# A shorter parameter chain, a regrouped first chunk, and eight buffers for re-read weights in a state-space and ternary feed-forward kernel

### What does this kernel compute?

```python
def attn(x, log_A, B_param, C_param, D_param, log_dt, gamma, beta, W_out, b_out):
    xn = layernorm(x) * gamma + beta
    dt = exp(log_dt)
    dA = exp(-exp(log_A) * dt[:, None]);  dB = B_param * dt[:, None]
    h = dA * h + dB * u[..., None]                 # a scan over time
    y = einsum('dn,bdn->bd', C_param, h) + D_param * u
    return x + einsum('btd,ed->bte', y, W_out) + b_out
def ternary(w):
    scale = max(mean(abs(w)), 1e-8)
    return clip(round(w / scale), -1, 1)
def ffn(x, W1, b1, W2, b2):
    return gelu(x @ ternary(W1).T + b1) @ ternary(W2).T + b2
xn = layernorm(x)
out = x + attn(xn, ...) + ffn(xn, ...)             # FF = 4096
```

### Which lines change?

Front end: the D row times the gamma row is formed in the two-partition row tile (`rD`) and broadcast straight from it; gamma comes to all partitions by a DMA issued from ScalarE's queue; a dummy Exp is issued first on ScalarE; log_A has its own semaphore and its Exp stands ahead of that of log_dt; the `keep_warm` matmuls are gone. First chunk: the 48 moment matmuls are split into 24 ahead of `ssm_local(0)` and 24 behind it; VectorE makes the second chunk's products (`make_u(1)`) before it works on the moments; k runs in the order 0, 1, D, 2, 3. Re-read of W1: eight buffers in place of four (four more on the area of W_out's weights, free after the last `wout`), loads in the order 0, 1, 3, 4, 2, 5, 6, 7, 8, and all of them ahead of the first loads of W2 for its mean.

```diff
@@ SyncE
-                for dst, o in ((lA, 0), (lB, 512), (lC, 1024)):
+                sy.dma_start(lA[:, :], abc_in.ap()[:, 0:512]).then_inc(d_lA, 16)
+                for dst, o in ((lB, 512), (lC, 1024)):
...
                     elif n == 3:
                         sy.wait_ge(s_ssm, M)
+                    elif n < 8:
+                        sy.wait_ge(s_wout, M)
                     else:
-                        sy.wait_ge(s_q1, NRES + n - 4 + 1)
-                    sy.dma_start(g2[n % 4][:, :],
-                                 w1_in.ap()[NRES + n, :, :]).then_inc(d_g2[n % 4], 16)
+                        sy.wait_ge(s_q1, NRES + 1)
+                    sy.dma_start(g2[n % 8][:, :],
+                                 w1_in.ap()[NRES + n, :, :]).then_inc(d_g2[n % 8], 16)
...
-                for n in range(6):
+                for n in (0, 1, 3, 4, 2, 5, 6, 7, 8):
                     load_w1_again(n)
-                for n in range(6, NP - NRES):
-                    load_w2_sum(n - 6)
-                    load_w1_again(n)
-                for i in range(NP - NRES - 6, NP):
+                for i in range(NP):
                     load_w2_sum(i)
@@ ScalarE
+                for r in range(2):
+                    ac.dma_start(gh[64 * r:64 * r + 64, :],
+                                 bc_row(rows_in, r * RWID + 512, 64, 512)).then_inc(d_gh, 16)
+                ac.dma_start(par[:, :], par_in.ap()).then_inc(d_par, 16)
                 ac.wait_ge(s_cst, 1)
+                ac.activation(dump[:, 0:1], cst[:, 0:1], AF.Exp)
+                ac.wait_ge(d_lA, 16)
+                ac.activation(lA[:, :], lA[:, :], AF.Exp).then_inc(s_exp, 1)
                 ac.wait_ge(s_row, 1)
-                ac.activation(dte[:, :], pY[:, 0:512], AF.Exp)
-                ac.wait_ge(d_abc, 48)
-                ac.activation(lA[:, :], lA[:, :], AF.Exp).then_inc(s_exp, 1)
-                ac.wait_ge(s_row, 2)
-                ac.activation(gh[:, :], pQ[:, 0:512], AF.Copy, bias=0.0,
-                              scale=1.0).then_inc(s_gh, 1)
+                ac.activation(dte[:, :], pY[:, 0:512], AF.Exp).then_inc(s_exp, 1)
...
-                        if done < NP and b * NF + f == 22 + 3 * done:
+                        if done < NP and b * NF + f == 24 + 3 * done:
                             abs2(done)
@@ VectorE
-                dv.wait_ge(s_exp, 1)
-                dv.wait_ge(d_abc, 48)
+                dv.wait_ge(d_rows, 16)
+                dv.tensor_tensor(rD[0:2, :], rows[0:2, 512:1024], rows[0:2, 1024:1536],
+                                 ALU.mult).then_inc(s_rD, 1)
+                dv.wait_ge(s_exp, 2)
+                dv.wait_ge(d_abc, 32)
+                dv.tensor_tensor(lB[:, :], lB[:, :], dte[:, :], ALU.mult)
                 dv.tensor_tensor(lA[:, :], lA[:, :], dte[:, :], ALU.mult)
-                dv.tensor_tensor(lB[:, :], lB[:, :], dte[:, :], ALU.mult)
-                dv.wait_ge(s_gh, 1)
-                dv.wait_ge(s_row, 3)
-                dv.tensor_tensor(wgD[:, :], gh[:, :], pQ[:, 512:1024],
-                                 ALU.mult).then_inc(s_wgD, 1)
...
                 make_u(0)
+                power(4)
+                dv.drain()
+                power(5)
                 stats(2)
-                dv.wait_ge(s_mom, 1)
+                stats(3)
+                dv.drain()
+                aggregate(1)
+                make_u(1)
+                finish_pair(1)
+                dv.wait_ge(s_mom, NKX)
@@ TensorE
-                def keep_warm(n):
-                    for _ in range(n):
-                        te.matmul(pX[:, 0:128], onesf[:, :], onesf[:, :], start=True, stop=True)
-                te.wait_ge(s_cst, 1)
-                keep_warm(5)
                 te.wait_ge(d_rows, 16)
-                for i, dst in enumerate((pY[:, 0:512], pQ[:, 0:512], pQ[:, 512:1024])):
-                    te.matmul(dst, rows[0:2, 1536:1664], rows[0:2, i * 512:(i + 1) * 512],
-                              start=True, stop=True).then_inc(s_row, 1)
-                keep_warm(6)
+                te.matmul(pY[:, 0:512], rows[0:2, 1536:1664], rows[0:2, 0:512],
+                          start=True, stop=True).then_inc(s_row, 1)
+                te.wait_ge(s_rD, 1)
+                for hf in range(2):
+                    inst = te.matmul(pW[:, hf * 512:(hf + 1) * 512],
+                                     rows[0:2, 1664 + hf * 128:1792 + hf * 128], rD[0:2, :],
+                                     start=True, stop=True)
+                inst.then_inc(s_bc, 1)
                 te.wait_ge(d_cC, 16)
-                te.wait_ge(s_wgD, 1)
-                bc_pair(pW, wgD, 256)
...
                 transpose_x(0)
-                for k in range(NKX):
+                moment(0)
+                moment(1)
+                moment(2)
                 te.wait_ge(s_gm, NU + 1)
                 te.wait_ge(d_we, 32)
                 for c in range(M):
...
                     ssm_local(c)
                     if c == 0:
+                        transpose_x(1)
+                        moment(3)
+                        moment(4)
+                        moment(5)
                         transpose_V(0)
-                        transpose_x(1)
                         chunk_Q(0)
```

More of the change, by code:

```diff
@@ L38 @@
               for p in STREAM_SLOT}
+RWID = 3 * 512 + 3 * 128
+K_ORDER = [0, 1, NU] + list(range(2, NU))
 BC_ORDER = [NU] + list(range(NU))
@@ L71, in _host_constants @@
     c["cWE"] = cWE.astype(np.float32)
-    cC = np.zeros((128, 4 * 128 + 2))
+    cC = np.zeros((128, 2 * 128 + 2))
     for hf in range(2):
         cC[64 * hf:64 * hf + 64, hf * 128:(hf + 1) * 128] = 1.0
-        cC[64 * hf, (2 + hf) * 128:(3 + hf) * 128] = 1.0
-        cC[64 * hf:64 * hf + 64, 512 + hf] = 1.0
+        cC[64 * hf:64 * hf + 64, 256 + hf] = 1.0
     c["cC"] = cC.astype(np.float32)
@@ L90, in build_nc @@
     abc_in = din("abc", [128, 3 * 512])
-    rows_in = din("rows", [2, 3 * 512 + 128])
+    rows_in = din("rows", [2, RWID])
     par_in = din("par", [128, NF + 24])
@@ L100, in build_nc @@
     cWE_in = din("cWE", [NV, M * 128])
-    cC_in = din("cC", [128, 514])
+    cC_in = din("cC", [128, 258])
     cID_in = din("cID", [128, 128])
@@ L142, in build_nc @@
           at("rwC", 2048, F32, a_XT + 16384)]
-    g2 = [at(f"g2_{i}", 2048, F32, a_H2 + 8192 * i) for i in range(4)]
+    g2 = [at(f"g2_{i}", 2048, F32, (a_H2 if i < 4 else a_H1) + 8192 * (i % 4))
+          for i in range(8)]
     p2 = [at("p2_0", 2048, F32, a_XT), at("p2_1", 2048, F32, a_R),
@@ L171, in build_nc @@
     lG = at("lG", 512, F32, a_W2Q + 8192)
-    wgD = at("wgD", 512, F32, a_W2Q + 10240)
+    rD = at("rD", 512, F32, a_W2Q + 10240)
     wk = [at(f"wk{k}", 512, F32, a_W2Q + 12288 + 2048 * k) for k in range(NKX)]
@@ L175, in build_nc @@
     gh = at("gh", 512, F32, a_XT + 2048)
-    rows = at("rows", 3 * 512 + 128, F32, a_XT + 6144)
-    cC = at("cCs", 514, F32, a_XT + 12800)
+    rows = at("rows", RWID, F32, a_XT + 6144)
+    cC = at("cCs", 258, F32, a_XT + 14336)
     xr = [at(f"xr{i}", D, F32, a_XT + 8192 * i) for i in range(2)]
@@ L211, in build_nc @@
     onesf = small("onesf", 128)
-    dump = small("dump", 1)
+    dump = small("dump", 2)
     tb = small("tb", 128)
@@ L240, in build_nc @@
         d_cC = sem("d_cC")
+        d_lA = sem("d_lA")
         d_abc = sem("d_abc")
+        d_gh = sem("d_gh")
         d_x = [sem(f"d_x{i}") for i in range(4)]
@@ L244, in build_nc @@
         d_par = sem("d_par")
+        d_tab = sem("d_tab")
         d_cid = sem("d_cid")
@@ L250, in build_nc @@
         d_rw = [sem(f"d_rw{i}") for i in range(3)]
-        d_g2 = [sem(f"d_g2_{i}") for i in range(4)]
+        d_g2 = [sem(f"d_g2_{i}") for i in range(8)]
         d_p2 = [sem(f"d_p2_{i}") for i in range(3)]
@@ L264, in build_nc @@
         s_exp = sem("s_exp")
-        s_gh = sem("s_gh")
         s_w = sem("s_w")
-        s_wgD = sem("s_wgD")
+        s_rD = sem("s_rD")
         s_wg = sem("s_wg")
@@ L322, in load_w1_sum @@
                         if p == 3:
-                            sy.wait_ge(s_mom, 1)
+                            sy.wait_ge(s_mom, NKX)
                         sy.dma_start(kr[p - 3][:, :], src).then_inc(d_kr[p - 3], 16)
@@ L423, in _ @@
                 gp.dma_start(cID[:, :], cID_in.ap()).then_inc(d_cid, 16)
-                gp.dma_start(par[:, :], par_in.ap()).then_inc(d_par, 16)
-                gp.dma_start(cQ[:, :], cQ_in.ap()).then_inc(d_par, 16)
-                gp.dma_start(PF[:, :], cP_in.ap()).then_inc(d_par, 16)
+                gp.dma_start(cQ[:, :], cQ_in.ap()).then_inc(d_tab, 16)
+                gp.dma_start(PF[:, :], cP_in.ap()).then_inc(d_tab, 16)
                 gp.wait_ge(s_zero, 1)
@@ L444, in _ @@
             def _(ac):
+                for r in range(2):
+                    ac.dma_start(gh[64 * r:64 * r + 64, :],
+                                 bc_row(rows_in, r * RWID + 512, 64, 512)).then_inc(d_gh, 16)
```

(92 more changed lines are left out.)

### Where does the old version spend its time?

One profiled execution on the slowest core, in us unless ns is written; L12 is line 12 of the kernel. 1 busy time (PEld: TensorE's weight loads), 2 busy tenths in 40 slices (PEclk: granted clock), 3 DMA queues, 4 the chain that ended last, 5 costly groups with the idle time before them and its releaser, 6 DMA issues.

```text
span 609.9 us, 9123 instructions; the slowest of 8 cores (603.2 to 609.9 us)
## 1 busy us (share of the span) xinstructions
PE 590.2 (97%) x3499; PEld 309.1 (51%) x3514; DVE 269.4 (44%) x439; ACT 232.7 (38%) x300; POOL 18.6 (3%) x34
## 2 busy tenths in 40 slices
PE   8969999999999789999999999999999999999998
PEld 5657777776444334444444444444444444444445
DVE  4768778873998400000089871022333222222232
ACT  2547899888443657776344433100000000000000
POOL 6000000000000000000000000000000000000000
PEclk9879999999999989999999999999999999999999
DMA  8976999959339966670228973022333332332231
GB/s 222 191 241 194 302 291 282 300 173 343 129 120 287 325 248 208 206 254 24 4 70 264 304 217 112 1 104 103 104 119 131 138 129 104 105 103 104 104 103 70
DMA packets 21758, 104.22 MB, mean 171 GB/s; under 512 B 2730, under 2 KB 3130, under 8 KB 14804
## 3 DMA queue, kind: packets, MB, share of 16 engines
q1 hardware_dynamic: 18436, 92.36, 47.4%
q0 software_dynamic: 3280, 11.28, 6.2%
HBM read 89.21 MB, written 16.78 MB: 174 GB/s over the span
## 4 chain that ended last, share of the span: by engine, by line
PE 84%; DMA 5%; DVE 4%; DVEq 3%; ACT 2%; issue 1%; ACTq 0%; SPq 0%; POOLq 0%
PE pX L978 10%; PE pY L978 9%; PE pQ L978 9%; PE pW L978 8%; PE pW L959 8%; PE pY L959 7%; PE pQ L959 7%; PE pX L959 7%; PE pW L884 7%; PE pY L862 5%; DMA g<-w 3%; DVEq L761 3%; DVE w1q L759 2%; DMA scr_yw<-yws 2%; PE pQ L915 1%
## 5 line engine op out<-in xcount | busy, mean ns | idle before, releaser
L959 PE MATMUL pW<-xT,w1q 128*128 128x512 bf16 x256 | 59.5, 387 | 3.8 <-DVE w1q L762 3.8
L978 PE MATMUL pX<-w2q,h 128*128 128x512 fp8e4 (+1 forms) x288 | 59.6, 367 | 0.0
L959 PE MATMUL pY<-xT,w1q 128*128 128x512 bf16 x256 | 57.9, 379 | 1.3 <-DVE w1q L762 1.3
L959 PE MATMUL pX<-xT,w1q 128*128 128x512 bf16 x256 | 57.9, 379 | 0.0
L959 PE MATMUL pQ<-xT,w1q 128*128 128x512 bf16 x256 | 57.9, 379 | 0.0
L884 PE MATMUL pW<-woT,yT 128*128 128x512 bf16 x241 | 54.6, 379 | 2.7 <-ACT yws L528 1.8
L978 PE MATMUL pQ<-w2q,h 128*128 128x512 fp8e4 x256 | 55.9, 379 | 0.0
L978 PE MATMUL pY<-w2q,h 128*128 128x512 fp8e4 x256 | 55.9, 379 | 0.0
L978 PE MATMUL pW<-w2q,h 128*128 128x512 fp8e4 (+1 forms) x256 | 52.5, 366 | 0.0
L690 DVE TENSOR_TENSOR u<-xn,gm 128x1024 bf16<-128x1024 bf16 x80 | 49.5, 683 | 1.6 <-ACT xn L479 1.4
L978 PEld LDWEIGHTS pX<-w2q,h 128*128 128x128 bf16 x288 | 28.2, 98 | 30.5
(11 more groups left out here) (129 smaller groups left out, 589.8 us busy)
## 6 DMA issues: line engine op xcount, KB each, us to landing
kr<-w SPq DMA_DIRECT2D x20, 1024.0 KB, 10.4
p<-w SPq DMA_DIRECT2D x13, 1024.0 KB, 7.3
g<-w SPq DMA_DIRECT2D x9, 1024.0 KB, 11.3
gx<-x SPq DMA_DIRECT2D x16, 512.0 KB, 6.7
scr_yw<-yws POOLq DMA_DIRECT2D x16, 512.0 KB, 7.6
xr<-x SPq DMA_DIRECT2D x16, 512.0 KB, 4.8
yr<-scr_yw SPq DMA_DIRECT2D x16, 512.0 KB, 5.6
out<-osb SPq DMA_DIRECT2D x15, 512.0 KB, 3.0
```

The costliest lines, as they stand in the source:

```text
L959: inst = te.matmul(pA[n % 8], w1q8[:, f * 1024 + k * 128:f * 1024 + (k + 1) * 128], x3[:, k, :, :], start=(k == 0), stop=(k == 7))
L978: inst = te.matmul(out_psum(e, n, cs), h[b][:, f * BT + tk * 128:f * BT + (tk + 1) * 128], w2q8[:, f * 1024 + cs.start:f * 1024 + cs.stop] ...
```

### What were the times without the change?

| | |
|---|---|
| median of 3 runs | 609.89 us (609.15 to 610.35) |
| time of the profiled execution | 611.8 us |
| its span, slowest core (core 0) | 609.9 us |
| spans of cores 0 to 7 | 609.9, 606.1, 606.3, 603.2, 605.9, 606.2, 603.6, 608.9 us |
| TensorE (PE) busy | 590.2 us, 97% |
| VectorE (DVE), ScalarE (ACT) busy | 269.4 us (44%), 232.7 us (38%) |
| DMA moved | 104.22 MB, mean 171 GB/s |

### Faster or slower?

Change in run time: -1.4%.

The kernel takes 601.62 us (601.34 to 602.07, 4 runs) against 610.12 us before: 8.5 us less, ratio 0.9857, 95% interval 0.9832 to 0.9883. The forecast was 597.5 us, in a range of 593.5 to 602 us.

What follows compares the result with a forecast made beforehand. TensorE, busy for nearly the whole span, was taken to bound the kernel, so only its idle or slowed stretches could give time. Sum: 609.9 - 7 (late stall) - 5.5 (front) = 597.4 us; predicted 597.5 us, range 593.5 to 602 us.

Steps and rivals of the forecast that it cites:

- late stall: First block of the first product: TensorE's 3.8 + 1.3 us wait for quantised W1 and 1.85 us of slowed matmuls go, about 7 us.
- earlier front: Kernel start up to the second local SSM: shorter parameter chain and regrouped first-chunk work give 5 to 6 us.
- shorter parameter chain: Start: a 1.28 us ScalarE table load and a 0.7 us VectorE product leave; first powers' pair near 10 us, not 15.09.
- some 15 us ahead of its use: Re-read of W1: with eight buffers and W2 behind, the last part should land some 15 us before its use.
- three reasons for the late landing: Last re-read part of W1: issued only after a buffer is free, shares the queue with W2 loads, takes 19.46 us to land.
- base of the sum: The 609.9 us from which the prediction subtracted its two gains.
- second local SSM: End of the front: its start was to move from 44.3 to about 38 or 39 us.
- slow pace: First float32 pairs on TensorE without warm-up matmuls: one or two lose 1.7 us each against 1.88 us at the fast pace.
- half of the moments and those products: First chunk: half of 8.96 us of moments goes behind the first local SSM, second chunk's products under them; 3.2 us wait goes.
- keep their pace: Chunks after the front: paced by TensorE at 7.0 us each; if that stays, all 5 to 6 us are kept.

### Why was the prediction right in direction and range, and 4 us too low?

The prediction gave 597.5 us by two terms, 7 us from the end of a late stall and 5 to 6 us from an earlier front, taken from 609.9 us. The measured time is 601.62 us against 610.12.

**The main cause: TensorE no longer waits for re-read W1, and the first chunks run about 3 us earlier.** The nine parts of W1 that are loaded a second time now have eight buffers in place of four and go ahead of the loads of W2; and the work around the first chunk is regrouped. With the re-read alone changed the kernel took 605.51 us, 4.65 us less than before, and with everything but the re-read 606.5 us, 3.7 us less. Together that is 8.3 of the 8.5 us: two independent gains, each shown alone. The second comes from the regrouping and not from the shorter parameter chain: with the new re-read and the old chain in both, the regrouping took the kernel from 605.51 to 600.9 us.

**Late stall: the mechanism right, the size that of one core.** TensorE waited for the last re-read part of W1, which was issued late and landed late. The prediction added the waits of 3.8 and 1.3 us and the 1.85 us by which the group of matmuls behind the stall was slow. From the first `mm1` (the first product of the feed-forward part) to the end the slowest core got 7.0 us shorter, as forecast. But this size belongs to one core in one execution. The wait was 1.8 to 5.1 us by core, 2.99 us on the mean, and that execution took 611.8 us where the median is 610.1. Over the timed runs the re-read alone gave 4.65 us, and on the mean of the cores the stretch from the first `mm1` to the end got 4.7 us shorter. The profile had the sign of it, a spread of 603.2 to 609.9 us between cores that do the same work; what removes a stall of such a kind gives most in the executions in which it was longest.

That the last part would land some 15 us ahead of its use held as well: on core 0 it was 13.5 us. The prediction named three reasons for the late landing (a buffer that had to come free, the queue shared with W2 loads, the 19.46 us of the load). The part is now issued 15.6 us earlier and lands 11 us faster. No run changed one of the three alone, so their shares stay open.

**The base of the sum: a span was taken for a time.** The prediction subtracted from 609.9 us, the span of the profiled execution, and offered the rest as the time. The times of the two profiled executions are 1.8 and 1.9 us above their spans. That the span of 609.9 and the median of 609.89 agree is chance, and so the base itself did no harm. As a span, 597.4 us compares with the 599.6 us measured, and the missing 2.2 us lie in the front. Counted by times, the 4.1 us are 2.35 in the stall (7 against 4.65) and 1.8 in the front (5.5 against 3.7). These are two ways to count the same miss, and are not to be added.

**Front: the term that was mis-sized.** The second local SSM (the 40 matmuls of `ssm_local` for the second chunk) was to start at 38 or 39 us; on core 0 it went from 44.34 to 41.16 us, and on the mean of the cores from 43.15 to 40.55. A large part of this was to come from the shorter chain (the first pair of float32 matmuls for the powers, which broadcasts a multiplier, "should start near 10 us"). It started at 12.77 us on the mean. With the old parameter chain put back, and all else as changed, the kernel took 600.9 us, no slower than 601.62. So the shorter chain, as built, gave nothing. Two things ate it:

- The new DMA of gamma and the small parameters, on a second queue, ran beside the loads of B and C. C landed 6.9 us after its issue (5.7 before), and VectorE, free of all else, waited 5.55 us for it. The prediction counted the operations taken off the chain and left out what the operations put in their place did to the loads that the chain also needs. With gamma and the small parameters moved off that queue the chain started 1.95 us earlier, the first pair at 10.96 us, and the kernel took 599.72 us. Gamma and the small parameters were moved together, so which of them counted more stays open.
- The pairs began at the slow pace, 3.75 and 2.94 us in place of 1.88. The prediction had this, as 1.7 us each for one or two pairs. Warm-up matmuls brought the pace back and moved the first product of the first chunk by only 0.5 us, since VectorE's order came next. The time with them alone, 601.48 us, is that of the kernel after.

With both undone the kernel took 598.99 us and the second local SSM started at 38.37 us on the mean, the 38 to 39 us of the prediction. The forecast of the front is met by a kernel that loads gamma later and warms TensorE up. That is in part luck, since there too the first pair starts at 12.11 us and not near 10.

**What did give the front its gain.** The regrouping moves half of the moment matmuls behind the first local SSM and makes the second chunk's products ahead of VectorE's work on the moments, as the prediction had it. It took the stretch from the first product to the second local SSM from 20.10 us (23.05 to 43.15) to 18.27 us (22.28 to 40.55). It is 18.3 us in each kernel with the regrouping, wherever the chain starts. The prediction followed half of the moments and those products; a second cause was not in it. The normalisation of the first chunk needs a square root from ScalarE and then a reciprocal from VectorE. VectorE now makes two of the powers behind the first chunk's products instead of ahead of that reciprocal, and on ScalarE the normalisation comes before the fourth eviction, so that it starts 1.19 us behind the square root instead of 2.26. Of the 2.9 us by which the first W_out product comes earlier, 0.8 us are there before the first `u`, and 1.8 us between it and the second local SSM.

**Kept to the end.** That the chunks keep their pace, so that an earlier front is kept, held: the first W_out product came 2.92 us earlier on the mean, and the first `mm1` 2.86 us.

### What carries over to other kernels?

Before a shorter chain of operations is credited, follow each of its inputs to the DMA that brings it, and ask what a new load does to the others in flight: here a broadcast of 256 KB on a second queue, issued beside the parameter loads, took back what the removed operations had given. When an item comes early, look for the next item in program order on the engine that consumes it; here a small square root behind a large eviction on ScalarE, and a small reciprocal behind two powers on VectorE, held the whole front. Keep span and time apart in a sum, and size a stall by its mean over cores and executions, not by the slowest core of one.

### What did the runs show of the hardware?

- A float32 128x512 pair takes 1.88 us at the fast pace and 3.75 us at the slow one, while the profile reads a granted clock of 1.00 for the whole stretch from 0 to 20 us. So early in a kernel the mean duration of a matmul tells the pace, not that row. The Trainium skill, "TensorE: Matmul & The Clock Gate", section "Wait — 56ns, not 53.3ns?", gives 106.7 ns for a 128-column matmul at 1.2 GHz and 55.6 ns at 2.4 GHz. The trace agrees: in the kernel after, core 0, the 40 matmuls of the second local SSM took 4.27 us (107 ns each) while the granted clock was 0.50, the level of 1.2 GHz, from 41.16 to 45.5 us, and those of the third 2.25 us (56 ns each) at a granted clock of 1.00.
- TensorE was never idle for long between 1.6 and 12.1 us of the kernel before (warm-up matmuls and products of two rows), and its pairs still began at the slow pace (3.11 us for the first on core 0). The next pair, the first that was fast from its start, began at 15.09 us there and at 14.28 to 14.84 us on the other cores. In the experiment with eight warm-up matmuls the first pair took 1.96 us on core 3 and 3.60 us on core 5, where C landed later.
- Broadcasting gamma's two rows of 2 KB to 64 partitions each, with the small parameters, cost twice the engine time per MB of the loads beside it (19.9% for 0.29 MB against 49.8% for 1.47 MB, core 0, 0 to 10 us). The Trainium skill, "DMA: Bandwidth & Descriptors", section "Queues, rings and completion order", says that each DMA engine takes turns between the queue rows that have work. The landing times fit that: with gamma on a queue of its own it landed in 4.5 us while C, issued just behind it on the other queue, needed 6.9 us; with gamma behind C on the same queue gamma took 4.8 us and C 5.1 us.
